# A recurrence over 64 sequences: table weighing placed later, swapped partition halves, joined products, and part of the decayed queries on GpSimd

## The diff under test

The weighing of the tables goes from places 10 to 15 of the step to its last two places, and waits for the two tables one by one. In the last batch of a head both halves of the keys are rotated before the queries. The two products of a rotation become one instruction into a tile of two planes, which the sum then reads. Of the decayed queries VectorE makes the second half in one instruction; GpSimd makes the first half, without the first chunk. Token rows of the even modes go to partitions 64 to 127 and those of the odd modes to 0 to 63, while features stay where they were; so some matmuls take rows of one half of the array and put their result on the other half.

```diff
-        RUNS, WRITES, DECAYED = SUPER, SUPER - 1, 1 + NT
+        RUNS, WRITES, DECAYED = SUPER, SUPER - 1, 2
...
-                      ["turn 0"], ["keys 4", "next 0"], ["weigh 0", "keys 5", "turn 1"], ["weigh 1", "keys 6", "next 1"],
-                      ["weigh 2", "keys 7", "next 2"], ["weigh 3", "turn 2", "next 3"], ["weigh 4", "weigh 5"],
-                      ["weigh 6", "weigh 7", "turn 3"]]
+                      ["turn 0"], ["keys 4", "next 0"], ["keys 5", "turn 1"], ["keys 6", "next 1"],
+                      ["keys 7", "next 2"], ["turn 2", "next 3"], ["weigh 0", "weigh 1", "weigh 2", "weigh 3"],
+                      ["turn 3", "weigh 4", "weigh 5", "weigh 6", "weigh 7"]]
...
                         sp.wait_ge(qd_done, DECAYED * (a + 1))
+                        sp.wait_ge(qd_first, a + 1)
                         both_reach(sp, l_gb, 32 * (b + 1))
                         both_reach(sp, l_eg, 64 * b)
                         load_eg(b)
...
-                    if i == 0:
-                        both_reach(act, l_tab, 64 * (h + 1))
-                        if h:
-                            act.wait_ge(rot_q, 2 * B * h)
+                    if p == 0:
+
+                        both_reach(act, l_tab, 64 * h + (32 * (z + 1) if h else 64))
+                    if i == 0 and h:
+                        act.wait_ge(rot_q, 2 * B * h)
...
-                def decayed(n, i):
...
+                def second_decayed(n):
+                    ts = slice(T // 2, T)
+                    dve.wait_ge(rot_q, 2 * (n + 1))
                     dve.tensor_tensor(Qd[:, n % 2, :, ts], EG[:, :, ts], KP[:, QUERY, :, ts], ALU.mult).then_inc(qd_done, 1)
...
-                    at, plane = (2, QUERY) if query else (0, n % 3)
-                    v(dve.tensor_tensor(tmpv[:, :, :], tab[:, at, :, ts], bcast(kqT[:, at, ts], 1, PAIRS), ALU.mult))
-                    v(dve.tensor_tensor(KP[:, plane, :, ts], tab[:, at + 1, :, ts], bcast(kqT[:, at + 1, ts], 1, PAIRS), ALU.mult))
+                    at = 2 if query else 0
+                    v(dve.tensor_tensor(terms[:, :, :, :], tab[:, at:at + 2, :, ts], bcast(kqT[:, at:at + 2, ts], 2, PAIRS), ALU.mult))
...
+                    if query and half == 0 and n:
+                        dve.wait_ge(qd_first, n)
                     v.wait()
-                    dve.tensor_tensor(KP[:, plane, :, ts], KP[:, plane, :, ts], tmpv[:, :, :], ALU.add).then_inc(done, 1)
+                    dve.tensor_tensor(KP[:, plane, :, ts], terms[:, 0, :, :], terms[:, 1, :, :], ALU.add).then_inc(done, 1)
...
+                    last = b % B == B - 1
...
-                        products(b, True, 0)
+                        products(b, not last, int(last))
...
-                        total(b, True, 0)
-                        products(b, False, 1)
+                        total(b, not last, int(last))
+                        products(b, last, int(not last))
...
-                        total(b, False, 1)
+                        total(b, last, int(not last))
...
-                        decayed(a, 2)
-                        decayed(a, 3)
+                        second_decayed(a)
...
+                def first_decayed(n):
+
+                    ts = slice(SPAN, T // 2)
+                    both_reach(pool, l_eg, 64 * (n + 1))
+                    pool.wait_ge(rot_q, 2 * n + 1)
+                    if n >= 2:
+                        pool.wait_ge(pe_o, RUNS * (n - 2) + GROUP)
+                    pool.tensor_tensor(Qd[:, n % 2, :, ts], EG[:, :, ts], KP[:, QUERY, :, ts], ALU.mult).then_inc(qd_first, 1)
...
                     only_below(1)
+                    first_decayed(n)
```

The swap of halves, in two of the matmuls it reaches (it also reaches the scores, the keys by token, and the loads and moves that fill `DB` and `col`):

```diff
-                            f = slice(64 * e, 64 * e + 64)
-                            last = pe.matmul(KS[f, 0, p, :], KP[f, k % 3, p, SPAN * c:SPAN * c + SPAN], S[f, c % 2, p, :], start=True, stop=True)
+                            f, to = slice(64 * e, 64 * e + 64), slice(64 * (1 - e), 64 * (1 - e) + 64)
+                            last = pe.matmul(KS[to, 0, p, :], KP[f, k % 3, p, SPAN * c:SPAN * c + SPAN], S[f, c % 2, p, :], start=True, stop=True)
...
-                            f = slice(64 * e, 64 * e + 64)
-                            last = pe.matmul(KS[f, 1, p, :], KD[f, k % 2, p, c, :], W[f, p, :], start=(c == 0 and p == 0), stop=(p == PAIRS - 1))
+                            f, at = slice(64 * e, 64 * e + 64), slice(64 * (1 - e), 64 * (1 - e) + 64)
+                            last = pe.matmul(KS[f, 1, p, :], KD[at, k % 2, p, c, :], W[at, p, :], start=(c == 0 and p == 0), stop=(p == PAIRS - 1))
```

More of the change, by code:

```diff
@@ L534, in move @@
                 for p in range(PAIRS):
-                    src = raw[64 * c2:64 * c2 + 64, arr, :, 2 * p + e::M].rearrange(
+                    src = raw[64 * c2:64 * c2 + 64, arr, :, 2 * p + 1 - e::M].rearrange(
                         "t (b i) h -> t h b i", i=NT)
@@ L633, in recurrence @@
         tab = sb("tab", [128, 4, PAIRS, T])
-        tmpv = sb("tmpv", [128, PAIRS, T // 2])
+        terms = sb("terms", [128, 2, PAIRS, T // 2])
         XL, EL = sb("XL", [128, C, C]), sb("EL", [128, C * C // 4])
@@ L650, in recurrence @@
          dve_s, qd_done, xt_done, pe_kd, kd_done, pe_m, act_m, pe_r, act_r, pe_w, act_w, pe_f, act_f,
-         s_dec, pe_o, act_o, stored, l_const, lanes_done) = sems[:40]
+         s_dec, pe_o, act_o, stored, l_const, lanes_done, qd_first) = sems[:41]
         l_win, l_ga, l_gb, l_eg, l_tab = (l_win0, l_win1), (l_ga0, l_ga1), (l_gb0, l_gb1), (l_eg0, l_eg1), (l_tab0, l_tab1)
@@ L718, in load_g @@
                             sp.dma_start(DB[at:at + C, :, cs, :].rearrange("p a c i -> p a (c i)"),
-                                         G_s[n // B, n % B, u, e::2, ts].unsqueeze(0).broadcast_to([C, PAIRS, T // 2])).then_inc(landed[u], 16)
+                                         G_s[n // B, n % B, u, 1 - e::2, ts].unsqueeze(0).broadcast_to([C, PAIRS, T // 2])).then_inc(landed[u], 16)
                 def load_tab(h):
@@ L905, in take, with chunk_decays @@
                                       bcast(DB[:, :, c, :], 1, 2), ALU.mult).then_inc(scored, 1)
-                def decayed(n, i):
[L908 to L915, removed]
+                def chunk_decays(n):
+                    if n >= 2:
+                        dve.wait_ge(pe_o, RUNS * (n - 1))
+                    both_reach(dve, l_eg, 64 * (n + 1))
+                    dve.tensor_copy(decay[:, n % 2], EG[:, :, SPAN - 1::SPAN]).then_inc(qd_done, 1)
+                def second_decayed(n):
+                    ts = slice(T // 2, T)
+                    dve.wait_ge(rot_q, 2 * (n + 1))
                     dve.tensor_tensor(Qd[:, n % 2, :, ts], EG[:, :, ts], KP[:, QUERY, :, ts], ALU.mult).then_inc(qd_done, 1)
@@ L975, in _ @@
                     if prepares:
-                        decayed(a, 0)
-                        decayed(a, 1)
+                        chunk_decays(a)
                         take(a, 4)
-                        dve.wait_ge(qd_done, DECAYED * a + 3)
                     if rotates:
@@ L991, in _ @@
                     if rotates:
-                        total(b, False, 1)
+                        total(b, last, int(not last))
                     if prepares:
-                        decayed(a, 2)
-                        decayed(a, 3)
+                        second_decayed(a)
                         take(a, 7)
-                        dve.wait_ge(qd_done, DECAYED * a + 5)
+                        dve.wait_ge(qd_done, DECAYED * (a + 1))
                     if rotates:
@@ L1076, in scores @@
                         for e in range(2):
-                            f = slice(64 * e, 64 * e + 64)
-                            pe.matmul(out[64 * e:64 * e + C, p].rearrange("p (z u) i -> p z (u i)", z=2), KP[f, key, p, t0:t1],
+                            f, to = slice(64 * e, 64 * e + 64), 64 * (1 - e)
+                            pe.matmul(out[to:to + C, p].rearrange("p (z u) i -> p z (u i)", z=2), KP[f, key, p, t0:t1],
                                       KP[f, kq, p, t0:t0 + SPAN], start=True, stop=True)
                         for e in range(2):
-                            f = slice(64 * e, 64 * e + 64)
-                            last = pe.matmul(out[64 * e + C:64 * e + SPAN, p, 0::3, :], KP[f, key, p, t1:t1 + C],
+                            f, to = slice(64 * e, 64 * e + 64), 64 * (1 - e)
+                            last = pe.matmul(out[to + C:to + SPAN, p, 0::3, :], KP[f, key, p, t1:t1 + C],
                                              KP[f, kq, p, t1:t1 + C], start=True, stop=True)
@@ L1095, in keys_by_token @@
                             for e in range(2):
-                                f = slice(64 * e, 64 * e + 64)
-                                last = pe.matmul(token_rows[f, z, p, :], KP[f, n % 3, p, t0:t0 + SPAN], ident[f, f], start=True, stop=True)
+                                f, to = slice(64 * e, 64 * e + 64), slice(64 * (1 - e), 64 * (1 - e) + 64)
```

(2 more changed lines are left out.)

## The program it belongs to

```python
qr = _l2norm(_rotary(q, cos, sin)) * scale      # cos, sin: own angles for each head and mode
kr = _l2norm(_rotary(k, cos, sin))
g = jnp.log(jnp.clip(tg * rho, 1e-06))
def step(S, inp):
    q_t, k_t, v_t, b_g, b_beta = inp
    S = S * jnp.exp(b_g)[..., None, None]
    kv = jnp.einsum('mbhk,mbhkv->mbhv', k_t, S)
    dv = (v_t[None] - kv) * b_beta[..., None]
    S = S + k_t[..., :, None] * dv[..., None, :]
    o_t = jnp.einsum('mbhk,mbhkv->mbhv', q_t, S)
    return (S, o_t)
S0 = jnp.zeros((M, B, H, DK, DV), jnp.float32)
_, ys = jax.lax.scan(step, S0, (qt, kt, vt, gt, bt))
o = jnp.einsum('tmbhv,hm->bthv', ys, mode_w)
```

## Where the time went without the edit

| | before |
|---|---|
| time, median of 3 runs (lowest to highest) | 4337.47 us (4314.27 to 4340.89) |
| the profiled execution: time, span | 4315.98 us, 4314.2 us |
| TensorE matmul busy | 3700.1 us (86%) |
| VectorE busy | 3549.2 us (82%) |
| ScalarE busy | 2900.0 us (67%) |
| GpSimd busy | 379.0 us (9%) |
| mean granted TensorE clock | 0.942 of full speed |

### Profiler output for the unedited kernel

The page is one execution under the profiler, slowest core; times in us unless marked ns, Lnnn a source line. Parts: engine busy times, 40 slices in busy tenths (PEclk is TensorE's granted clock), DMA queues, the critical chain, the costliest instruction groups (busy, mean ns, idle before and its releaser), DMA issues. The chain is left out here.

```text
span 4314.2 us, 194233 instructions
## 1 busy us (share of the span) xinstructions
PE 3700.1 (86%) x85713; PEld 3023.6 (70%) x85713; DVE 3549.2 (82%) x6909; ACT 2900.0 (67%) x9768; POOL 379.0 (9%) x220
## 2 busy tenths in 40 slices
PE   4513898899899989998999799979997999969999
PEld 2202787778778867886788688868876888756666
DVE  5766899799979988998899889979997899825665
ACT  5753677777677767776777677767776777744443
POOL 1230000000100100100010000000000000000000
PEclk8755899999999999998999999999999999989999
DMA  4664122221221222222222222222212221121110
GB/s 110 164 174 121 57 63 67 62 63 58 77 58 58 58 77 58 58 64 71 58 60 65 68 59 67 61 66 64 63 58 69 60 63 58 45 72 28 35 35 8
DMA packets 345515, 289.30 MB, mean 67 GB/s; under 512 B 147032, under 2 KB 292320, under 8 KB 342624
## 3 DMA queue, kind: packets, MB, share of 16 engines
q1 hardware_dynamic: 344672, 276.86, 23.2%
HBM read 215.92 MB, written 60.82 MB: 64 GB/s over the span
## 5 line engine op out<-in xcount | busy, mean ns | idle before, releaser
L941 DVE TENSOR_TENSOR run_EL<-run_XL 128x30 f32<-128x30 f32 (+14 forms) x1920 | 644.6, 336 | 66.0
L942 DVE TENSOR_TENSOR run_XL<-run_XL,run_EL 128x30 f32<-128x30 f32 (+14 forms) x1920 | 637.3, 332 | 65.9
L1011 POOL TENSOR_TENSOR run_DB<-run_DB,run_below 128x1024 f32<-128x1024 f32 x128 | 305.6, 2387 | 3145.4 <-DVE run_KP L928 1683.4
L1078 PE MATMUL run_SP<-run_KP 64*32 64x128 f32 x8192 | 556.9, 275 | 27.0 <-DVE run_SC L904 12.8
L814 ACT ACTIVATE run_DB<-run_DB,run_col 128x64 f32<-128x64 f32 x2048 | 541.4, 350 | 4.8 <-POOL run_DB L1011 1.0
L904 DVE TENSOR_TENSOR run_SC<-run_SP,run_DB 128x512 f32<-128x512 f32 x512 | 341.2, 684 | 193.0 <-PE run_SP L1082 118.7
L821 ACT ACTIVATE run_KD<-run_PR,run_col 128x64 f32<-128x64 f32 x2048 | 481.8, 329 | 17.1 <-PE run_PR L1097 9.1
L1078 PEld LDWEIGHTS run_SP<-run_KP 64*32 64x32 f32 x8192 | 414.6, 108 | 95.8 <-issue 74.8
L827 ACT ACTIVATE run_R<-run_KS,run_col 128x64 f32<-128x64 f32 x1792 | 416.9, 326 | 62.4 <-PE run_KS L1105 62.0
L1097 PE MATMUL run_PR<-ident,run_KP 64*64 64x64 f32 x8192 | 301.9, 224 | 153.1 <-ACT run_KD L821 153.1
L834 ACT ACTIVATE run_Sdec<-run_S,run_decay 128x64 f32<-128x64 f32 x1536 | 416.9, 374 | 0.0
(11 more groups left out here) (200 smaller groups left out, 7348.5 us busy)
## 6 DMA issues: line engine op xcount, KB each, us to landing
run_DB<-G_s SPq DMA_DIRECT2D x512, 128.0 KB, 2.9
run_EG<-EG_s SPq DMA_DIRECT2D x512, 128.0 KB, 2.9
KQ_s<-proj_win SPq DMA_DIRECT2D x32, 768.0 KB, 7.4
run_win<-KQ_s SPq DMA_DIRECT2D x256, 96.0 KB, 1.9
run_tab<-TAB_s SPq DMA_DIRECT2D x64, 256.0 KB, 3.6
run_V<-V_s SPq DMA_DIRECT2D x128, 128.0 KB, 3.1
V_s<-proj_vv SPq DMA_DIRECT2D x64, 128.0 KB, 3.1
TAB_s<-tab_tab SPq DMA_DIRECT2D x64, 128.0 KB, 2.4
```

Source lines behind the costliest of these rows:

```text
L941: v.link(dve.tensor_tensor(e, bcast(XL[:, r + 1:, r], 2, done), bcast(XL[:, r, 0:done], 1, rows), ALU.mult))
L942: less = dve.tensor_tensor(XL[:, r + 1:, 0:done], XL[:, r + 1:, 0:done], e, ALU.subtract)
L1078: pe.matmul(out[64 * e:64 * e + C, p].rearrange("p (z u) i -> p z (u i)", z=2), KP[f, key, p, t0:t1], KP[f, kq, p, t0:t0 + SPAN], start=Tr ...
```

## Forecast, written ahead of the run

The prediction took nearly full VectorE and TensorE in ordinary steps, and ScalarE's table wait at seven head changes, to set the time. Gains of 91 and 45 us, together 136 from about 4326, gave 4190 us, range 4120 to 4275.

## Timing with the edit

Run time went down by 3.0%.

The change brings the median from 4333.26 us (4 runs) to 4197.59 us (4190.41 to 4215.42, 4 runs): ratio 0.9699, 95% interval 0.9655 to 0.9744, so 3.0% faster. The profiled executions took 4315.98 and 4190.41 us.

What follows compares the result with a forecast made beforehand.

Steps and rivals of the forecast that it cites:

- The head change: At seven head changes, ScalarE's wait for new tables shrinks; excess falls from 19.7 to 6 to 7 us, gaining 91 us.
- the last two places of the step open 6.1 us after the old one: Weighing on ScalarE moves 6.1 us later, reaching it near 2032.7, with all tables there at 2042.48.
- The ordinary steps: VectorE loses 1.5 us of work a step, of which 0.7 us counts in 64 steps: 45 us.
- I let 0.7 us of that reach the end: Of VectorE's 1.5 us saved per ordinary step, 0.7 us shortens the kernel, as TensorE has little slack behind it.
- The swap, counted as nothing: Swapped partition halves cost nothing, since pairs of matmuls still use different halves of the array's rows.
- The loss of 3.5 us a step: If matmuls crossing halves overlap less, TensorE needs 3.5 us more in 64 steps: near 4414 us; slower by over 1%: 0.07.
- GpSimd's share: GpSimd's part of the decayed queries runs while VectorE transposes; its 9% of busy time leaves room.

Runs made afterwards that it cites:

- the first kernel: The changed kernel with VectorE making the product of the second half of the decayed queries once more in each step: 4347.35 us, ratio 1.0037 to before.

## Review

### Why the prediction came out near, and where its steps missed

**The main cause.** The gain is the removal of a wait that ScalarE, in program order, made seven times for a new head's tables. Before, it waited 114.2 us for them in all, TensorE waited 16.65 us behind it in one such step, VectorE then waited up to 10.0 us for TensorE's scores, and such a step took 72.6 us; after, ScalarE waited 1.7 us in all and the step took 55.1. That is 122.5 of the 129.4 us that the steps of the recurrence lost. With the weighing of the tables placed late, and nothing else changed, the kernel took 4209.27 us (ratio to before 0.9743, interval 0.9692 to 0.9793), with everything else and not this 4313.89 us (0.9986, interval 0.9965 to 1.0007).

**The total, 4190 us, was near the measured 4197.59 us, and in part by luck**: two of its terms were mis-sized, in opposite directions.

**The head change: forecast 13 us each, 91 us in all; measured 17.5 us each, 122.5 us in all.** The mechanism, ScalarE's wait, was right; the size was not, for two reasons of about 2 us each. The forecast took a head change to be 19.7 us longer than an ordinary step, from one window of each; the means of the kernel before give 72.6 - 50.8 = 21.8 us. And it left 6 to 7 us of that standing, where 55.1 - 50.7 = 4.4 us were left.

The step behind the second is "the last two places of the step open 6.1 us after the old one". ScalarE copies a block of values once in each of the eight chunks of a step. The old place of the weighing comes behind the copy of chunk 5, the new ones behind that of chunk 7. The forecast took the time between the copies at 2102.86 and 2108.97 in a step without weighing, but the first of these belongs to chunk 6. The copy of chunk 5 in that step is this one, in ScalarE's timeline of the kernel before:

```profile
2095.93 0.40 ACT L882 COPY run_W<-run_WP 128x256 f32<-128x256 f32 x1
```

From 2095.93 to the copy of chunk 7 at 2108.97 are 13.0 us, not 6.1. Laid on the head change of that trace, whose copy of chunk 5 was at 2026.63, ScalarE reaches the new place near 2039.7; four weighings take 2.56 us (seen after), and ScalarE had both tables by 2042.48. So hardly any wait was to be expected, and none of note was left. A single wait for both tables at 2039.7 would have cost some 3 us, an estimate from these times; so most of the gain is the later place and at most a few microseconds the split of the wait. What remains of the excess, 4.4 us, is about the eight weighings themselves (2 x 2.56 us).

**The ordinary steps: forecast 45 us from VectorE's 1.5 us less work, 0.7 us in each of 64 steps; measured 0.1 us a step, 5 us in 46 steps.** The step that failed is "I let 0.7 us of that reach the end". VectorE did lose about what was forecast: 1.2 us for a pair of decayed-query products, and 0.06 us in each joined product (2.38 us from the first product to the sum before, 2.32 after). But it lost the pair just ahead of its wait for ScalarE's exponentials, and that wait grew from 1.0 to 2.4 us a step. Being busy 48.49 of 51.5 us did not make VectorE the engine that sets the step: at full clock (a mean granted clock of 1.00) the ordinary step was 50.7 us before and 50.5 after, and with one more product of 1.22 us on VectorE behind that wait it was 50.6. With ScalarE's scaling of the keys made 3.7 us a step shorter it was 49.3. So at full clock ScalarE's work lies on the path that sets the step, and VectorE had about 1 us to spare. That this path is the hand-offs between TensorE and ScalarE through the eight chunks is argued from the order of the work, not shown by itself, and why only 1.2 of the 3.7 us came through stays open. So does how much of the path is TensorE's own time: leaving out half of the score matmuls freed only 0.25 us of its busy time a step.

**The swap, counted as nothing, was nothing.** With token rows left on the halves of their features, and the rest of the change kept, the kernel took 4187.66 us, at the same ratio to before (0.9699). The loss of 3.5 us a step, named in the prediction as the strongest way to a slower kernel, did not come.

**GpSimd's share was free.** GpSimd was busy 116 us longer, and nothing on the other engines shows a price for it that the times can tell.

**What the prediction did not name: TensorE's clock.** Before, the seven head changes had a mean granted clock of 0.80 to 0.86, after 1.00: in one of them TensorE did 0.52 us of work in 17 us, and the clock stood at 0.50 when the work came back, from 2044.16 to about 2048.7. So a part of the 17.5 us is the clock's. At full clock those 4.5 us of work would have taken about half, which puts the part near 2 us in that step; this is an estimate, not a run. The sum took the whole excess of the step and so had this part in it unnamed. The Trainium skill, "TensorE: Matmul & The Clock Gate", section "What's actually happening", says that there are two states only, half and full clock, set by how busy the engine has lately been; the trace agrees on the two states, with 1.00 before the wait and 0.50 behind it.

### What to carry to other kernels

On an engine with a fixed order of work, put an instruction that waits for a DMA as late as its consumer allows; one wait in program order holds up everything behind it, on other engines too. When a wait is laid on a step without it, match the rows by what they compute, here by the chunk, not by which copy comes near. Before an engine's saved time is counted, look at whether its next wait would end any sooner; and leave the engine that feeds TensorE some slack, since a short wait of TensorE was followed here by a loss several times its own length.

### What the runs showed of the hardware that was not expected

In the kernel with 1.22 us more of VectorE work a step, a wait of 1.44 us of TensorE was followed by some 20 us at half clock, and in 18 us of these TensorE was busy for 18.00 us: steady work at half clock did not at once bring the full clock back. After the 16.65 us wait of the kernel before it was back some 4.5 us after the work. The ordinary steps of the first kernel with a clock below 0.95 took 57.6 us on average in place of 50.7, so such a fall cost about 7 us, and 15 of these 16 steps began with a wait of more than 1 us (13 of 14 in the kernel with less ScalarE work); 6 and 7 steps with such a wait kept full clock, so the wait made the fall likely and not certain. That is how the kernel with less ScalarE work became 90 us slower than the change (4287.19 us, 0.9894 of before against 0.9699), and the one with more VectorE work 150 us slower (4347.35 us), though at full clock their steps were shorter or nearly the same.

Joining two float32 products of 1024 elements into one of 2048 saved only 0.06 us from start to start. The Trainium skill, "VectorE: DVE Perf Modes", section on the TRN2 errata, gives a float32 sum of two tensors a fixed part of 151 cycles, (N + 151) / 0.96 ns, so 2291 ns for 2048 elements; the trace agrees for the joined product (2287 ns on average). By that formula alone the join would save 157 ns, an estimate from that page; the measured 0.06 us is less, and two products in a row already overlapped before: the second started 1.13 us after the first, which took 1.21.
